# Eight-core decoder kernel: opening reordered so that the second norm and the queries precede the counting

## The edit

In the slots, TensorE turns the second norm's output and makes the queries ahead of the first half of the counts. After that half the masks of query tiles 0 and 2 are made, and the maxima of these tiles for heads 0 to 3 stand between the rounds of the second half, with more PSUM banks planned for their scores. VectorE's one-hot pieces are placed between the steps of the two norms. Unread matmuls (`keep_clock`) are put ahead of several waits of TensorE and ahead of each round of counts. The copies of the first counts stand behind the queries' copies on ScalarE. One clearing moves from ScalarE to GpSimd. GpSimd's two loops over the logarithms become one, and their readers wait for one tile instead of four. Two scores and maxima of head 4 stand ahead of the turn of the first group's maxima.

```diff
--- before.py
+++ after.py
@@ -41,6 +41,8 @@
 HALF_TILE = PAIRS // 2 // BOTH
 TOGETHER, DIGITS = 8, LO // 2
 OPENING_SPARE = (12, 6)
+TURN_SPARE, PRODUCT_SPARE, QUERY_SPARE, COUNT_SPARE = (6, 2), 3, (7, 2), 1
+FIRST_HALF, SECOND_HALF = range(0, NT, 2), range(1, NT, 2)
 GPC = P // (HD * HG)
 STACK = 3 * HD + 2
 EPS = 1e-5
...
 
         plan_prepare("gate", "bx", ("y", 0), ("y", 1), "cT", ("kT", 0), ("kT", 1), ("hnT", 0), ("hnT", 1), ("o", 0),
                      ("o", 1), ("v", 0), ("v", 1), ("x1T", 0), ("x1T", 1), ("qT", 0), ("qT", 1),
-                     *(("mask", i) for i in range(NT)))
+                     *(("mask", i) for i in (*FIRST_HALF, *SECOND_HALF)))
         for n in range(CR):
             plan.add(("cnt", n), 2, 3)
-        for hd in range(NH):
+        first = [(hd, i) for hd in range(HG) for i in FIRST_HALF]
+        second = [(hd, i) for hd in range(HG) for i in SECOND_HALF]
+        for k, (hd, i) in enumerate(first):
+            plan.add(("s", hd, i), (0, 1, 5, 6)[k % 4])
+        for k, (hd, i) in enumerate(second):
+            plan.add(("s", hd, i), (0, 1, 7)[k % 3])
+        for hd in range(HG, NH):
             plan_scores(hd)
         plan.add(("mT", 0), 4)
         for g in range(NG):
...
@@ -496,13 +504,15 @@
 
                 c = g // GPC
                 f = plan[(k + "T", c)]
-                sp.wait_ge(f.read, f.at(b))
+                sp.wait_ge(hi_ready.sem, hi_ready.at(b, "kq".index(k) * DC + c + 1))
                 if k == "q":
                     cleared = (q_early_cleared, q_early_cleared, q_third_cleared, q_fourth_cleared)[g]
                     sp.wait_ge(cleared, 2 if g < 2 else 1)
                 rows = slice((g % GPC) * HG * HD, (g % GPC + 1) * HG * HD)
                 parts = (hi_part, lo_part, hi_part) if k == "k" else (hi_part, hi_part, lo_part)
-                for j, part in enumerate(parts):
+                for j, part in sorted(enumerate(parts), key=lambda x: x[1] is lo_part):
+                    if part is lo_part:
+                        sp.wait_ge(f.read, f.at(b))
                     sp.dma_start(stack[k][g][j * HD:(j + 1) * HD, :, :].bitcast(F32),
                                  part[k][c][rows, :].bitcast(F32)).then_inc(stacked[k][g].sem, 16)
 
...
@@ -586,14 +598,15 @@
                             .then_inc(rstd2_ready.sem, 1)
 
             def finish_logs():
-                for t in range(NT):
-                    pool.wait_ge(penalty_made, t + 1)
-                    pool.tensor_tensor(probs[:, t, :], probs[:, t, :], probs[:, NT + t, :], ALU.subtract)\
-                        .then_inc(log_summed, 1)
-                for t in range(NT):
-                    pool.wait_ge(log_high_ready, t + 1)
-                    pool.tensor_tensor(log_low[:, t, :], probs[:, t, :], log_high[:, t, :].bitcast(F32), ALU.subtract)\
-                        .then_inc(logs_ready, 1)
+                for t in range(NT + 1):
+                    if t < NT:
+                        pool.wait_ge(penalty_made, t + 1)
+                        pool.tensor_tensor(probs[:, t, :], probs[:, t, :], probs[:, NT + t, :], ALU.subtract)\
+                            .then_inc(log_summed, 1)
+                    if t:
+                        pool.wait_ge(log_high_ready, t)
+                        pool.tensor_tensor(log_low[:, t - 1, :], probs[:, t - 1, :],
+                                           log_high[:, t - 1, :].bitcast(F32), ALU.subtract).then_inc(logs_ready, 1)
 
             def attend(b, other):
                 pool.wait_ge(sim_floored, 1)
@@ -668,14 +681,13 @@
                         act.wait_ge(f.full, f.at(n))
                         act.copy(v1[:, 2 * c:2 * c + 2, :, 0:HD],
                                  f.ap[:, :].rearrange("p (i h d) -> p i h d", i=2, h=NH)).then_inc(f.read, 1)
-                    counted(n, COUNTS[0])
                 if slot == 11:
                     features(n, "x1T", x1T)
-                    clear_stack(2, q_third_cleared)
                 if slot == 12:
                     for c in range(DC):
                         chunk_high(n, c, "q")
                 if slot == 13:
+                    counted(n, COUNTS[0])
                     counted(n, COUNTS[1])
                     make_logs(n)
                 yield
...
@@ -830,10 +842,12 @@
                                             ALU.subtract, ALU.mult)
                 ins.then_inc(ready.sem, 1)
 
-            def add_to(b, name, dst, other, halves=range(DC)):
+            def add_to(b, name, dst, other, halves=range(DC), between=None):
 
                 for c in halves:
                     f = plan[(name, c)]
+                    if c and between:
+                        between()
                     dve.wait_ge(f.full, f.at(b))
                     two = slice(2 * c, 2 * c + 2)
                     dve.tensor_tensor(dst[:, two, :], f.ap[:, :].rearrange("p (i d) -> p i d", i=2),
...
@@ -885,6 +899,12 @@
                     make_digits()
                     settle()
                 if slot == 4:
+                    def high_digits(s):
+                        own, shape = slice(s * KSEL, (s + 1) * KSEL), [KSEL, HI, PAIRS // HALF_TILE, HALF_TILE]
+                        dve.tensor_tensor(hot_hi[own, :, s, :].rearrange("p v (b q) -> p v b q", q=HALF_TILE),
+                                          hi_b[own, :].rearrange("p (b q) -> p b q", q=HALF_TILE).unsqueeze(1).broadcast_to(shape),
+                                          digit_table[own, 0:HI, :].unsqueeze(2).broadcast_to(shape), ALU.is_equal)
+
                     dve.wait_ge(gate_opened, 1)
                     mark(dve.reciprocal(gate_e, gate_d))
                     f = plan["bx"]
@@ -897,54 +917,54 @@
                     dve.wait_ge(f.read, f.at(n))
                     dve.tensor_tensor_scan(states, decay[:, 0:1].broadcast_to([SS, T]), gated, 0.0, ALU.mult, ALU.add)\
                         .then_inc(states_ready.sem, 1)
-                    for s in range(2):
-                        own, shape = slice(s * KSEL, (s + 1) * KSEL), [KSEL, HI, PAIRS // HALF_TILE, HALF_TILE]
-                        dve.tensor_tensor(hot_hi[own, :, s, :].rearrange("p v (b q) -> p v b q", q=HALF_TILE),
-                                          hi_b[own, :].rearrange("p (b q) -> p b q", q=HALF_TILE).unsqueeze(1).broadcast_to(shape),
-                                          digit_table[own, 0:HI, :].unsqueeze(2).broadcast_to(shape), ALU.is_equal)
-                if slot == 7:
+                    high_digits(0)
+                    digits = [one_hot(half, range(LO)) for half in range(2)]
+
+                    def next_digits(half, pieces):
+                        for _ in range(pieces):
+                            next(digits[half])
+
                     dve.wait_ge(xd_ready.sem, xd_ready.at(n, 1))
                     add_to(n, "y", h, h)
                     statistics(n, pre_steps, h, var_ready)
                     output_row()
-                    rest(one_hot(0, range(8)))
+                    next_digits(0, 1)
                     dve.wait_ge(rstd_ready.sem, rstd_ready.at(n, 1))
                     normalise(h, hn, hn_ready)
                     for c in range(DC):
                         chunk_low(n, c, "k")
                     expert_squares()
-                    rest(one_hot(0, range(8, LO)))
-                if slot == 10:
+                    high_digits(1)
+                    next_digits(0, 1)
                     dve.wait_ge(xd_ready.sem, xd_ready.at(n, 2))
-                    add_to(n, "o", h, x)
+                    add_to(n, "o", h, x, between=lambda: next_digits(0, 1))
                     statistics(n, pre_steps, h, var_ready)
                     expert_thresholds()
-                    rest(one_hot(1, range(8)))
-                if slot == 11:
+                    next_digits(0, 1)
                     dve.wait_ge(rstd_ready.sem, rstd_ready.at(n, 2))
                     normalise(h, x1, x1_ready)
-                    rest(one_hot(1, range(8, LO)))
-                    for c in range(DC):
-                        chunk_low(n, c, "q")
-                if slot == 14:
-                    yield
-                    for i in range(NT):
-                        f = plan[("mask", i)]
-                        dve.wait_ge(f.full, f.at(n))
-                        dve.tensor_scalar(mask[:, i, :], f.ap[:, :].bitcast(BF16)[:, 0:T], 0.0, NEG,
-                                          ALU.is_equal, ALU.mult).then_inc(f.read, 1)
-                        yield
-
-                if slot == SLOTS - 1:
-                    for hd in range(HG):
-                        for i in range(NT):
+                    next_digits(0, 4)
+                    next_digits(1, 2)
+                    chunk_low(n, 0, "q")
+                    next_digits(1, 1)
+                    chunk_low(n, 1, "q")
+                    next_digits(1, 5)
+                    dve.wait_ge(hot_ready.sem, hot_ready.at(n, 2))
```

(96 more changed lines are left out.)

## The computation

```python
def _layernorm(x, axis=-1, eps=1e-05):
    m = jnp.mean(x, axis=axis, keepdims=True)
    v = jnp.var(x, axis=axis, keepdims=True)
    return (x - m) / jnp.sqrt(v + eps)
...
q = (x_q @ W_q.T).reshape(b, nq, H, HD)
c_kv = x_kv @ W_kv_down.T
c_sel = c_kv[jnp.arange(b)[:, None, None], indices]
kv = (c_sel @ W_kv_up.T).reshape(b, nq, K, 2, H, HD)
k = kv[:, :, :, 0]
v = kv[:, :, :, 1]
scores = jnp.einsum('bqhd,bqkhd->bqkh', q, k) * SCALE
attn = jax.nn.softmax(scores, axis=2)
out = jnp.einsum('bqkh,bqkhd->bqhd', attn, v).reshape(b, nq, d)
return out @ W_out.T
...
x = _layernorm(x + _L0_attn_ref(x, ...), axis=-1)
x = _layernorm(x + _L0_xattn_ref(x, ctx_1024, itok_BxSx64_0_2047, ...), axis=-1)
...
```

## Where the time went without the edit

| what | before |
|---|---|
| time, median of 2 runs | 368.91 us (364.24 and 373.58) |
| profiled execution: its own time | 363.04 us |
| profiled execution: span of its slowest core | 361.1 us |
| spans of the eight cores | 356.4 to 361.1 us |
| granted TensorE clock, mean of a core | 0.912 to 0.924 |
| TensorE matmuls busy | 311.2 us, 86% |
| VectorE busy | 272.1 us, 75% |
| ScalarE busy | 165.1 us, 46% |
| GpSimd busy | 101.0 us, 28% |

### One profiled run, no edit

One profiled execution on the slowest core, in us unless ns is written; L12 is line 12 of the kernel. 1 busy time (PEld: TensorE's weight loads), 2 busy tenths in 40 slices (PEclk: granted clock), 3 DMA queues, 4 the chain that ended last, 5 costly groups with the idle time before them and its releaser, 6 DMA issues. The chain is left out here.

```text
span 361.1 us, 5083 instructions; the slowest of 8 cores (356.4 to 361.1 us)
## 1 busy us (share of the span) xinstructions
PE 311.2 (86%) x1704; PEld 224.3 (62%) x1704; DVE 272.1 (75%) x708; ACT 165.1 (46%) x319; POOL 101.0 (28%) x113
## 2 busy tenths in 40 slices
PE   3679997899999989768999999999998577979982
PEld 1337865356565534428999945999997466645631
DVE  8699815878888844984885577977999878786672
ACT  1342649237455668206223325586756223295300
POOL 8311232800000000040275346244544202160020
PEclk9998685559999999997999999999999796999998
DMA  5908429400212200007044782300000000000000
GB/s 97 257 27 127 51 58 133 102 2 2 81 38 64 56 3 0 2 0 236 0 119 119 179 128 67 116 2 2 2 2 0 0 0 3 0 2 0 0 3 29
DMA packets 24914, 19.00 MB, mean 53 GB/s; under 512 B 6616, under 2 KB 22552, under 8 KB 24888
## 3 DMA queue, kind: packets, MB, share of 16 engines
q1 hardware_dynamic: 24312, 18.41, 23.1%
q10 hardware_dynamic: 576, 0.26, 0.4%
HBM read 15.13 MB, written 0.26 MB: 43 GB/s over the span
## 5 line engine op out<-in xcount | busy, mean ns | idle before, releaser
L961 DVE CUSTOM_DVE_ANT_0 bank<-bank,mask 128x512 f32<-128x512 f32 x64 | 43.3, 706 | 7.8 <-PE bank L1218 7.4
L1218 PE MATMUL bank<-k_stack,q_stack 128*128 128x512 f32 x64 | 31.7, 541 | 2.2 <-DVE mx L961 2.2
L1237 PE MATMUL bank<-q_stack,k_stack 128*128 128x512 f32 x64 | 26.9, 438 | 1.4 <-ACT e L755 0.9
L984 DVE SCALAR_TENSOR_TENSOR probs<-e,cntT 128x512 f32<-128x512 f32 x30 | 20.3, 686 | 9.2 <-ACT e L755 9.1
L584 POOL TENSOR_TENSOR rstd<-ve,neg_half 128x4 f32<-128x4 f32 x2 | 2.1, 1058 | 86.1 <-DVE ve L823 86.1
L2449 POOL TENSOR_TENSOR m_rstd<-m_ve,m_neg_half 128x2 f32<-128x2 f32 (+1 forms) x9 | 7.6, 843 | 61.6 <-DVE m_ve L2605 39.0
L1551 POOL TENSOR_TENSOR e_w_low<-room,e_w_high 128x1024 fp32r<-128x1024 f32 x8 | 19.1, 2397 | 16.9 <-ACT e_w_high L1646 16.8
L755 ACT ACTIVATE e<-bank 128x512 f32<-128x512 f32 x30 | 17.7, 599 | 12.0 <-PE bank L1237 11.8
L2021 PE MATMUL bank<-wqkv_high,e_nT_high 128*128 128x384 f32 x64 | 22.6, 354 | 0.6 <-DVE e_nT_low L1731 0.6
L750 ACT ACTIVATE probs<-bank 128x512 f32<-128x512 f32 x34 | 20.1, 598 | 6.2 <-PE bank L1237 5.2
L1218 PEld LDWEIGHTS bank<-k_stack,q_stack 128*128 128x128 f32 x64 | 14.5, 234 | 13.4 <-DVE mx L961 10.2
(11 more groups left out here) (397 smaller groups left out, 860.2 us busy)
## 6 DMA issues: line engine op xcount, KB each, us to landing
room<-in_L_ffn_w_dram SPq DMA_DIRECT2D x8, 512.0 KB, 4.6
q_stack<-wqkv_high SPq DMA_DIRECT2D x12, 128.0 KB, 5.2
k_stack<-wqkv_high SPq DMA_DIRECT2D x8, 128.0 KB, 5.8
room<-in_L_ffn_k_proj_dram SPq DMA_DIRECT2D x2, 512.0 KB, 6.7
m_fw_raw<-in_L_ffn_o_proj_dram SPq DMA_DIRECT2D x1, 1024.0 KB, 6.5
m_fw_raw<-in_L_attn_w2T_dram SPq DMA_DIRECT2D x1, 1024.0 KB, 5.4
ft<-in_xT_dram SPq DMA_DIRECT2D x1, 512.0 KB, 9.3
x<-in_x_dram SPq DMA_DIRECT2D x1, 512.0 KB, 12.8
```

What stands on the lines that cost most here:

```text
L961: dve.tensor_tensor_reduce(f.ap[:, :], f.ap[:, :], mask[:, i, :], 1.0, TINY, ALU.add, ALU.max, mx[:, i, hd:hd + 1]).then_inc(f.read, 1)
L984: dve.scalar_tensor_tensor(out=probs[:, k % (2 * HG), :], in0=e[:, weighed_before(k) % AHEAD, :], scalar=1.0, in1=cntT[:, t, :], op0=ALU.m ...
L1218: pe.matmul(f.ap[:, :], q_stacks[g][:, hd % HG, i * P:(i + 1) * P], k_stacks[g // 2][:, hd % HG, :], start=True, stop=True).then_inc(f.ful ...
L1237: pe.matmul(f.ap[:, :], k_stacks[g // 2][:, n, t * P:(t + 1) * P], q_stacks[g][:, n, :], start=not logged, stop=True).then_inc(f.full, 1)
```

## Measured

The edit cost 1.7% of the run time.

| | before | changed |
|---|---|---|
| time, median | 364.41 us (10 runs) | 374.67 us (11 runs) |
| ratio, without disturbed runs | | 1.017, 95% interval 1.0117 to 1.0223 |
| profiled execution: its own time | 363.04 us | 373.47 us |
| spans of the eight cores | 356.4 to 361.1 us | 361.7 to 371.7 us |
| median span of the eight cores | 358.5 us | 362.4 us |

The kernel became slower by 1.7%. A second comparison gave 1.0164 (1.0126 to 1.0201). The medians in the table hold disturbed runs too; the ratio does not, nor does the median of 370.0 us over the changed kernel's runs behind it, and these are the numbers to go by.

A forecast was written before the change was run, and what follows sets the result against it. TensorE, nearly always busy behind the opening, was taken as the bound: the attention starts at nearly its old time, 77 to 78 us, with 1 us allowed for the clock. From 364.24 us this gave 362.5 us, between 358.5 and 367.0.

The forecast's parts named there:

- this chain: Opening: last count copy about 61 us, fourth subtraction about 73, `max_low` near 74, attention 77 to 78 us.
- the second norm's turn 5 us earlier: Opening, TensorE: without 6.22 us of counts ahead, the turn comes at about 37 us instead of 41.76.
- the last count copy at about 61 us: Opening: counts behind queries, with maxima and unread matmuls between, end at about 61 us instead of 56.68.
- `max_low` near 74 us: VectorE, ahead of the attention: waits for the logarithms, beginning near 74 us, where it began at 73.45.
- the attention at nearly the old time, 77 to 78 us: Start of the attention: waiting for logarithms cancels the earlier maxima; it was at 78.02 us before.
- the premise of the sum: Behind the opening: TensorE nearly always busy, so the change is worth what it moves the attention's start.
- the allowance: TensorE's clock: may come up a little earlier through the unread matmuls; 1 us in all allowed.
- its other side: Counts run slower, last copy at 65 us, everything behind 4 us later, 367.5 us; over 2% slower: chance 0.03.

The follow-up runs named there:

- second comparison: The changed kernel as it is, run again against the kernel before on another chip, where the kernel before took 365.0 us: ratio 1.0164 (1.0126 to 1.0201).

## Looking back

### Why the prediction was wrong

The prediction was no change to speak of, 362.5 us, between 358.5 and 367.0. The kernel became 1.7% slower (1.0117 to 1.0223), about 370 us, and a second comparison gave 1.0164.

**The main cause.** The change brings the second norm forward by 6.1 us on the median core, and two costs in the opening eat all of that gain: VectorE waits 5.0 us for a copy on ScalarE, and unread matmuls take 2.4 us. So the attention starts 0.8 us later than before. The rest of the loss, 3.1 of the 3.9 us in the median span, lies behind the start of the attention, where the clock was lower in part, and its cause is open.

The first cost is a wait. The change puts all counts behind the queries, and the last copy of counts ends at 61.3 us on the median core, where it ended at 55.9. The logarithms of the counts start from there, and ScalarE, which runs its instructions in order, copies the first group's maxima only behind its fourth copy of a log sum. This fixes 13.35 us from the last count copy to `max_low`, VectorE's last step on the maxima ahead of the attention, on every core, while the maxima are done 5 us earlier. With the maxima copied ahead of the third log copy it took 8.8 us. With the loops over the logarithms split again it took 10.9 us, so the merged loop carries half of the wait. The second cost is the unread matmul ahead of each round of counts: without them the last count copy came 2.4 us sooner behind the second norm. With both costs taken out, the kernel went on one chip from 1.0164 to 0.9961 of the time before, 7.4 us less. How much of the late counts comes from the scores that now stand between their rounds (4.45 us on the slowest core, by their durations) no run separates.

**What held.** The prediction named this chain: the second norm's turn 5 us earlier (the copy of it came 6.1 us earlier on the median core), the last count copy at about 61 us (61.27), `max_low` near 74 us (74.64), and the attention at nearly the old time, 77 to 78 us (78.00 against 77.22 before). On the median core each of these numbers was right. The reason given for the first was only part of it: the turn was said to wait behind 6.22 us of counts, but VectorE had the second norm's output ready only at 39.49 us on the slowest core before, 2.3 us ahead of the turn at 41.76.

```profile
37.99 1.50 DVE L829 TENSOR_SCALAR x<-h,mv,rstd 128x256 f32<-128x256 f32 x4
```

On the median core VectorE has this output at 35.2 us in the changed kernel and had it at 39.1 before. So some 4 us of the gain come from VectorE, whose one-hot pieces were moved, and the sum did not name it.

**The first step that failed** was the premise of the sum: that behind the opening TensorE is nearly always busy, so that the change is worth what it moves the start of the attention, with 1 us off for a clock that comes up earlier. On the median core the attention started 0.8 us later but the span grew by 3.9 us. The stretch from the first turned score to the first product with the values grew from 7.1 to 8.2 us, and from there to the first expert product from 80.1 to 81.7 us. On the slowest core the whole difference of 10.6 us in span is 3.6 us at the start of the attention, 0.5 and 1.1 us in these two stretches, and 5.4 us behind them, where the clock stayed at the half level from 165 to about 184 us. The sign of the allowance was wrong in the end. On core 0 the granted clock was 1.00 from 35 to 45 us, where it had been 0.80 and 0.50, but then 0.50 from 50 to 55 us, where it had been 1.00, and 0.50 from 80 to 85 us, where it had been 0.60.

**The second step that failed** was to take one core for all eight. The metric is the slowest core, and there the last count copy ended at 64.85 us and the attention started at 81.59 us, 3.6 us later than on the slowest core before. The prediction had this as its other side, with the last copy at 65 us, but as a slow count. What the traces show is a TensorE that is late in the opening. On that core its products with the states and for the context ran at the half clock, 3.69 and 3.62 us where the slowest core before had 1.99 and 1.98:

```profile
16.82 3.69 PE L1127 MATMUL bank<-wcT,states 64*128 64x256 f32 x8 [1.89 <-DVE states L918]
20.43 3.62 PE L1113 MATMUL bank<-ctxT,wdT 128*128 128x512 f32 x4
```

The half clock is not new there. In the kernel before, core 0 had it too:

```profile
17.12 3.40 PE L1105 MATMUL bank<-wcT,states 64*128 64x256 f32 x8 [1.90 <-DVE states L898]
20.45 3.78 PE L1091 MATMUL bank<-ctxT,wdT 128*128 128x512 f32 x4
```

Core 0 turned the first norm at 26.72 us, and all eight cores did so between 24.65 and 26.83 us, most of them waiting for VectorE. In the changed kernel six cores turn it at 23.7 to 24.6 us, and the two late ones at 27.7 and 27.9. With VectorE earlier, a late TensorE is no longer hidden. The second late core, 7, did not have these products at the half clock; its TensorE stood 3.81 us in a wait for a DMA, as it had for 2.7 to 3.2 us on three cores of the kernel before:

```profile
15.96 1.92 PE L1163 MATMUL bank<-attended,beta 128*128 128x256 f32 x4 [3.81 <-DMA attended<-in_L_attn_WoutT_dram]
```

On a late core the unread matmuls do not lie in a wait. In the kernel with only the maxima moved, VectorE had the first norm's output ready at 25.81 us on one core (24.43 us and 1.38 us long), but TensorE was still at the keys, ran six unread matmuls, and turned it at 29.90 us:

```profile
24.80 3.78 PE L1246 MATMUL bank<-cT,wupT 128*128 128x512 f32 x4 [0.68 <-ACT cT L634]
28.38 1.68 PE L1083 MATMUL bank<-ident_bf 128*128 128x512 bf16 x6
29.90 1.04 PE L1105 MATMUL bank<-ident,x 128*128 128x128 f32 x8
```

The last count copy spread over 2.4 us between the cores before, and over 4.6 us after. Which cores are late differs between executions, so how late the slowest one starts is in part chance.

**The gain.** Of the 6.1 us by which the second norm came earlier nothing reached the attention in the changed kernel. With both costs taken out the attention started 4.9 us earlier than in the profile before, and the kernel was still only 0.4% faster (0.9961, 0.9934 to 0.9988). Between the first turned score and the first product with the values it took 9.7 us where it took 7.1. The first exponential now starts 1.9 us behind that score instead of 0.7, since it waits for the fourth log copy and a table load of 1.28 us; the other half of this stretch's growth is not explained. The Trainium skill, page "ScalarE: Activation LUTs", section "What ACT_TABLE_LOAD costs", measures about 1283 ns for such a load, whichever set; the trace agrees.

**Open.** That VectorE and TensorE waited 5 us for the logarithms is shown, and that taking this wait and the unread matmuls at the counts away takes 2.0% off. Why the clock behind the attention was lower in the changed kernel is not settled, and with it most of the first failed step. No run held the order of the work fixed and moved only the time at which the pause of TensorE at about 157 us begins.

### What to carry to other kernels

When work is moved ahead, ask of every engine which instruction stands ahead of the one that the new critical path needs: here the copy of the maxima stood behind the logarithms in both kernels. Before, the last log copy had ended 5.9 us ahead of it; after, the maxima were the ones that had to wait. A merged loop that delivers its first result earlier delivers its last one later, so see who waits for the last. Unread matmuls that lie in a wait on most cores can lie on the path of a core that comes late, so cost them there too. An earlier start of the longest stage is not yet a shorter kernel: look at the clock behind it.

### What the runs showed of the hardware that was not expected

The same pause of TensorE was followed by a different clock. These are the first matmuls behind it on core 0, of the kernel before and of the changed one:

```profile
159.00 1.24 PE L2104 MATMUL bank<-ident_bf 128*128 128x512 bf16 x5 [3.34 <-PEq L203]
```

```profile
160.14 2.29 PE L2140 MATMUL bank<-ident_bf 128*128 128x512 bf16 x5 [3.33 <-PEq L205]
```

The pause took 3.34 and 3.33 us, and behind it five matmuls took 1.24 us at the full clock and 2.29 us at the half. On the other cores the pause was as long. In the kernel before the five matmuls took 1.24 us on five cores and 1.92 to 2.05 us on three; in the changed kernel they took 2.29 us on all eight, and in its second profile on seven. By the Trainium skill, page "TensorE: Matmul & The Clock Gate", section "What's actually happening", the monitor behind the clock runs freely and does not start anew with a kernel, so that the moment of a change depends on where the work falls; pauses of one length with different outcomes agree with that. Why it was nearly every core of the changed kernel, no run here shows. The slowest core then stayed at a clock of 0.50 from 165 to 180 us, although TensorE was busy for all of 170 to 180 us (5.00 of 5.00 us in each window): it spent ten busy microseconds at the half clock. Its stage behind the first expert product was 5.4 us longer than on the slowest core before.
